# Row sums moved to ScalarE, quantizing started four blocks earlier, one reciprocal moved behind a broadcast

## The chip, the cores and the metric

One Trainium2 chip, all 8 of its cores, each running the same program on its own quarter of one of two sequences. The time is device microseconds of the slowest core, median over runs; lower is better.

## The reference

A transformer layer: an attention block and a ternary-quantized gated MLP, each between a layer norm on its input and one on its output. Cut to what matters here:

```python
x = x + _layernorm(attn(_layernorm(x)))      # x: 2 x 4096 x 2048, f32
x = x + _layernorm(ffn(_layernorm(x)))

# attn, per head of 128: q, lk are rms-normed, then rotated
def rmsnorm(x, w): return x * rsqrt(mean(x * x) + EPS) * w
entries = einsum('bcr,bcrh->bch', softmax(h @ Wc), h)   # whole sequence, blocks of 16 tokens
ck, cv  = rope(rmsnorm(entries @ Wk)), entries @ Wv     # compressed keys and values
# softmax over compressed entries and a sink, plus softmax over a window of 128, then @ Wo

# ffn: weights are replaced by sign * group mean of |w| (groups of 64), or 0
scale = mean(|w_g|); q = clip(round(w_g / scale), -1, 1); w_hat = q * scale
gu = x @ w_hat_gu.T; h = silu(gate) * up; out = rms_norm(h) @ w_hat_p.T
```

## The kernel before

Each core runs these stages one behind the other. Every engine has one in-order stream of instructions, written in the order of the Python source; waits are on semaphores that the source names.

**Casts.** Eight-MB pieces and larger of the weights are cast to bf16 in DRAM by transfers issued from POOL. A barrier (BAR0) stands behind most of them, so the compute begins at about 1176 us.

**Prefix (L495 to L550).** 32 blocks of 128 tokens of the whole sequence. For each: load (`sb_xc`), layer norm (`emit_ln`, L429), a dot product with `Wc` on VectorE (L504), Exp on ScalarE (L510), a group sum on TensorE (L513), four matmuls into `psc` and `pbB` (L532) with their evictions on VectorE (L537).

**Own tokens (L655 to L677).** 9 blocks of 128 of the core's own tokens: the same layer norm, then 16 transposes on TensorE into one bank, each copied by VectorE into `sb_xnT`.

**Heads (L888 on).** 16 heads. For each, 8 chunks of queries go through scores, softmax and the product with values (`emit_scores`, `emit_chain`), and between the chunks one step of the next head's front is run: projections (L704), rms norm and rotation (`emit_rms_rope`, L719) for q over 1024 columns and for lk over 1152.

**Output projection, second residual block (L1062 on, 8 blocks with two layer norms each), MLP, last residual block (8 blocks, one layer norm each).**

**Quantizing.** 384 steps (256 of gate/up, then 128 of the down projection, named gu and p) are spread over the stages by `pump_quant(n)` (L468), which emits n steps into all streams at that place. A step is: a transposing load issued on ScalarE's queue (L351), an AND on VectorE (L355), and, for each of two halves, a matmul (L363), a ScalarE copy (L367), a matmul (L371), a ScalarE copy (L376); the four VectorE operations of the step before (L392 to L402), and a write of its result issued from POOL (L416). Before the change 12 steps go into each of prefix blocks 10 to 31 (264 steps), 8 into each own-token block (72), and the last 48 go 2 by 2 between the chunks of heads 0, 1 and 2.

**The layer norm.** `emit_ln` takes the row sum with VectorE's reduction (L434) and the sum of squares with ScalarE's Square and its accumulator (L436); neither waits for the other. Then small VectorE operations (L442 for the mean, L444 for the mean square, L446, L448), Sqrt on ScalarE (L450), a reciprocal (L452), L453, and, where the result is wanted in bf16, ScalarE's scale and shift (L457).

**The rms norm.** `emit_rms_rope` collects the mean square of each column in one partition, `sb_row` (L733), takes Sqrt on ScalarE (L738) and the reciprocal on VectorE, both over one partition and all columns (L741), spreads the row over 128 partitions by a matmul with ones (L746, pieces of 512 columns, all through the one bank `ptrf`), and copies each piece to `sb_rsqb` (L750). The next VectorE operation (L754) needs all pieces.

Of the kernel before, what the change touches and what calls it, by code (L numbers as in the profile page):

```python
# [131 lines left out]
def build_program():  # L132
    nc = bass.Bass("TRN2", target_bir_lowering=False)
    Sc = Sched(nc)
# [119 lines left out]
    sb_row = sba("sb_row", [1, TEXT], F32, at=a); a += TEXT * 4  # L254
# [11 lines left out]
    sb_dump = sba("sb_dump", [128, D], BF16)  # L266
# [160 lines left out]
    dump_guard = []  # L427

    def emit_ln(x_ap, out_bf_ap, deps):  # L429
        nonlocal dump_guard  # L430
        sl = lnst["sl"]; lnst["sl"] ^= 1
        st = sb_stat[:, sl * 10:sl * 10 + 10]
        cons = lnst["cons"][sl]
        t_sum = Sc.op("vector", lambda e: e.reduce_sum(st[:, 0:1], x_ap, AX.X),  # L434
                      waits=deps + cons)
        t_sq = Sc.op("scalar", lambda e: e.activation(  # L436
            sb_dump[:], x_ap, AF.Square, accum_out=st[:, 1:2]),
            waits=deps + cons + dump_guard)
        dump_guard = [t_sq]
        lnst["cons"][sl] = []  # L440
        cons = lnst["cons"][sl]
        t1 = Sc.op("vector", lambda e: e.tensor_scalar(  # L442
            st[:, 2:3], st[:, 0:1], 1.0 / D, None, ALU.mult), waits=[t_sum])
        t2 = Sc.op("vector", lambda e: e.tensor_scalar(  # L444
            st[:, 3:4], st[:, 1:2], 1.0 / D, None, ALU.mult), waits=[t_sq])
        t3 = Sc.op("vector", lambda e: e.tensor_tensor(  # L446
            st[:, 4:5], st[:, 2:3], st[:, 2:3], ALU.mult), waits=[t1])
        t4 = Sc.op("vector", lambda e: e.tensor_tensor(  # L448
            st[:, 5:6], st[:, 3:4], st[:, 4:5], ALU.subtract), waits=[t2, t3])
        t5 = Sc.op("scalar", lambda e: e.activation(  # L450
            st[:, 6:7], st[:, 5:6], AF.Sqrt, bias=sb_cst[:, 0:1]), waits=[t4])
# [44 lines left out]
    for i in range(PFX):  # L496
        sl = i % 2
        t_x = x_pend.pop(i)
        if i + 1 < PFX:
# [5 lines left out]
            sb_dump[:], sb_xnbf[:, sl, :], 1.0, sb_wcrep[:], ALU.mult, ALU.mult,  # L505
            accum_out=sb_stat[:, 20:21]), waits=[t_xn] + dump_guard)
        dump_guard = [t_wc]
        if i >= 10:
            pump_quant(3)
        t_ew = Sc.op("scalar", lambda e: e.activation(  # L510
            sb_stat[:, 21:22], sb_stat[:, 20:21], AF.Exp, bias=sb_cols[:, 2:3]),
            waits=[t_wc])
        t_sm = Sc.op("tensor", lambda e: e.matmul(  # L513
            bkMS.t[0:8, 0:1], sb_patt8[:], sb_stat[:, 21:22], start=True, stop=True),
            waits=bkMS.wr_waits() + [t_ew])
# [7 lines left out]
            sb_attbf[:, 0, 1:9], sb_patt8b[:], sb_stat[:, 21:22], None, ALU.mult),  # L523
            waits=[t_ew, t_blk_g[0]] if t_blk_g[0] else [t_ew])
        t_blk_g[0] = None
        if i >= 10:
            pump_quant(3)
        ev_toks = []
        tm = None
        for q4 in range(4):  # L530
# [4 lines left out]
                waits=bnk.wr_waits() + [t_blk])  # L535
            bnk.set_writer(tm)
            te = Sc.op("vector", lambda e, q4=q4, b=bnk: e.tensor_scalar(  # L537
                sb_entsc[:, q4 * 512:(q4 + 1) * 512], b.t[0:8, 0:512],
                sb_stat[0:8, 23:24], None, ALU.mult),
                waits=bnk.rd_waits() + [t_rc] + (ent_dmas[-2:] if q4 == 0 else []))  # L540
# [14 lines left out]
        waits=ent_dmas)  # L555
# [3 lines left out]
    for kd in range(16):  # L559
        for tt in range(2):  # L560
            tm = Sc.op("tensor", lambda e, kd=kd, tt=tt: e.transpose(
                bkTB.t[:, 0:128], sb_entbf[:, tt, kd * 128:(kd + 1) * 128], sb_idbf[:]),
                waits=bkTB.wr_waits() + t_eb)
            bkTB.set_writer(tm)
            te = Sc.op("vector", lambda e, kd=kd, tt=tt: e.tensor_copy(
                sb_xnT[:, kd, tt * 128:(tt + 1) * 128], bkTB.t[:, 0:128]),
                waits=bkTB.rd_waits())
# [3 lines left out]
    def emit_ckcv(is_ck):  # L571
# [3 lines left out]
        for kd in range(16):  # L575
# [21 lines left out]
        waits=bkMS.rd_waits())  # L597
# [3 lines left out]
        waits=[t_ce])  # L601
# [117 lines left out]
    def emit_rms_rope(ncol, toff, gain_col, out_ap, deps):  # L719
# [6 lines left out]
        for nb in range((ncol + 511) // 512):  # L726
# [8 lines left out]
                waits=bkMS.rd_waits())  # L735
            bkMS.add_reader(te)
            rs_toks.append(te)
        t_sd = Sc.op("scalar", lambda e: e.activation(  # L738
            sb_row[0:1, 0:ncol], sb_row[0:1, 0:ncol], AF.Sqrt, bias=sb_cst[0:1, 1:2]),
            waits=rs_toks)  # L740
        t_rc2 = Sc.op("vector", lambda e: e.reciprocal(  # L741
            sb_row[0:1, 0:ncol], sb_row[0:1, 0:ncol]), waits=[t_sd])
        bc_toks = []
        for nb in range((ncol + 511) // 512):
            f0 = nb * 512; cw = min(512, ncol - f0)
            tm = Sc.op("tensor", lambda e, f0=f0, cw=cw: e.matmul(  # L746
                bkTF.t[:, 0:cw], sb_onesr[:], sb_row[0:1, f0:f0 + cw],
                start=True, stop=True), waits=bkTF.wr_waits() + [t_rc2])
            bkTF.set_writer(tm)
            te = Sc.op("vector", lambda e, f0=f0, cw=cw: e.tensor_copy(  # L750
                sb_rsqb[:, f0:f0 + cw], bkTF.t[:, 0:cw]), waits=bkTF.rd_waits())
            bkTF.add_reader(te)
            bc_toks.append(te)
# [561 lines left out]
```

How the kernel before makes its waits and increments, by code:

```python
                def body(eng):  # L91
                    seen = {}
                    for kind, fn, waits, tok in self.items[eng_name]:
                        for (sem, val) in waits:
                            key = id(sem)
                            if seen.get(key, 0) < val:
                                eng.wait_ge(sem, val)
                                seen[key] = val
                        inst = fn(eng)
                        if tok is not None:
                            inst.then_inc(tok[0], 16 if kind == "dma" else 1)
```

## Time and profile before

| | |
|---|---|
| median of 2 runs | 11071.47 us (11064.57 to 11078.37) |
| the profiled execution | 11051.94 us, its span 11050.3 us |
| VectorE busy | 3128.0 us, 28% of the span |
| ScalarE busy | 1925.9 us, 17% |
| TensorE matmuls busy | 3818.9 us, 35% |

The page shows one execution on the slowest core. Busy shares are means over stages that differ: the casts (to about 1176 us) keep only the transfers busy, the prefix lasts to about 3865 us, the own tokens to 4680 us, the heads to 7815 us, the output projection and the second residual block to 8628 us, the two halves of the MLP to 10925 us, the last residual block to the end. No compute engine is busy for half of the span, so what an edit is worth must be read from what waits for what in its stage.

### The profile page before, as it was taken

What the parts mean: (1) busy time and instruction counts of PE and PEld (TensorE: products, weight loads), DVE (VectorE), ACT (ScalarE), POOL (GpSimd) and SP (SyncE); (2) the same over time, 40 slices, a digit from 0 to 9 for tenths busy, and PEclk for the clock granted to TensorE, in tenths of its full rate; (3) what the DMA queues carried; (4) which work ended last, traced back from release to release, by engine and by line L of the source; (5) the groups of instructions that cost most, each with busy time, mean ns of one, the idle gap of its engine ahead of it and who ended that gap; (6) DMA issues with size and microseconds to landing.
All of it is one profiled execution on the core that took longest, in us unless ns stands there. A gap on an engine that the chain in (4) does not pass through costs nothing.

```text
span 11050.3 us, 61857 instructions; the slowest of 8 cores (11028.2 to 11050.3 us)
## 1 busy us (share of the span) xinstructions
PE 3818.9 (35%) x13190; PEld 1295.2 (12%) x13190; DVE 3128.0 (28%) x7044; ACT 1925.9 (17%) x3417; POOL 265.0 (2%) x409
## 2 busy tenths in 40 slices
PE   0000022222222222233333333333332676567752
PEld 0000000000000000011011111111110232223221
DVE  0000244444444444433433333333103100000002
ACT  0000233333333222212222222222101000000000
POOL 0000000000000000000000000000000000000000
PEclk9999999999999955555555555555665898789876
DMA  9999622222222222211110000000012454345434
GB/s 101 111 110 110 104 66 70 64 69 64 69 65 65 68 57 63 60 25 37 34 23 10 10 10 10 8 10 2 22 29 88 99 107 94 70 94 108 93 77 127
DMA packets 1226707, 691.48 MB, mean 63 GB/s; under 512 B 1085805, under 2 KB 1185526, under 8 KB 1210358
## 3 DMA queue, kind: packets, MB, share of 16 engines
q0 software_dynamic: 39776, 236.85, 13.9%
q10 hardware_dynamic: 1000448, 302.06, 13.3%
q1 hardware_dynamic: 186134, 148.62, 4.6%
q8 instruction: 133, 2.18, 0.1%
q14 instruction: 216, 1.77, 0.1%
HBM read 586.59 MB, written 270.53 MB: 78 GB/s over the span
## 4 chain that ended last, share of the span: by engine, by line
PE 27%; DMA 24%; DVE 14%; ACT 13%; another core or an unknown queue 11%; issue 10%; ACTq 1%; DVEq 1%; SPq 0%; POOL 0%; POOLq 0%
DMA sb_wt<-wbf_gu 8%; DMA sb_wsl<-whatT_gu 6%; PE pbA L1134 5%; PE pbA L1180 5%; PE pbA L704 4%; DMA sb_wt<-wbf_p 4%; ACT sb_shs L367 4%; PE ptrf L371 4%; DMA ffnsc<-sb_mtmp 3%; DVE sb_row L741 2%; PE pmisc L363 2%; PE pbA L1034 2%; ACT sb_shf L376 2%; DMA aosc<-sb_mtmp 1%
## 5 line engine op out<-in xcount | busy, mean ns | idle before, releaser
L363 PE MATMUL pmisc<-sb_absq,sb_I 128*2 128x512 bf16 x768 | 449.6, 585 | 1832.1 <-DVE sb_absq L355 1832.1
L367 ACT ACTIVATE sb_shs<-pmisc 2x512 bf16<-2x512 f32 x768 | 450.8, 587 | 2024.6 <-PE pmisc L363 2002.4
L371 PE MATMUL ptrf<-sb_shs,sb_E 2*128 2x512 bf16 x768 | 445.9, 581 | 638.7 <-ACT sb_shs L367 638.7
L1134 PE MATMUL pbA<-sb_xn2T,sb_wsl 128*128 128x512 bf16 x2048 | 544.8, 427 | 275.6 <-DMA sb_wsl<-whatT_gu 275.6
L355 DVE TENSOR_SCALAR sb_absq<-sb_wt 128x1024 uint16<-128x1024 uint16 x384 | 163.5, 426 | 1451.2 <-DMA sb_wt<-wbf_gu 882.8
L376 ACT ACTIVATE sb_shf<-ptrf 128x512 bf16<-128x512 f32 x768 | 458.6, 597 | 651.1 <-PE ptrf L371 646.8
L402 DVE SCALAR_TENSOR_TENSOR sb_what<-sb_mq,sb_ssq 128x512 bf16<-128x512 bf16 x768 | 531.4, 692 | 109.4 <-DVE sb_ssq L398 69.2
L1180 PE MATMUL pbA<-sb_hh,sb_wsl 128*128 128x512 bf16 x2048 | 509.8, 415 | 25.9 <-DMA sb_wsl<-whatT_p 23.4
L704 PE MATMUL pbA<-sb_xnT,sb_wsl 128*128 128x512 bf16 (+1 forms) x2048 | 467.7, 390 | 91.5 <-ACT sb_qf L712 50.1
L513 PE MATMUL pmisc<-sb_stat,sb_patt 128*8 128x1 f32 x64 | 6.0, 163 | 1419.0 <-ACT sb_stat L510 1419.0
L1144 PE MATMUL pbB<-sb_xn2T,sb_wsl 128*128 128x512 bf16 x2048 | 462.9, 379 | 0.0
L434 DVE TENSOR_REDUCE sb_stat<-sb_xc 128x1 f32<-128x2048 f32 x41 | 93.3, 2276 | 1245.6 <-DMA sb_xc<-xb 1240.4
L1154 DVE TENSOR_TENSOR sb_hh<-pbB,sb_evf 128x512 bf16<-128x512 f32 x128 | 88.5, 691 | 1175.1 <-PE pbB L1144 1175.1
L398 DVE TENSOR_TENSOR sb_ssq<-sb_sgq,sb_shf 128x512 uint16<-128x512 uint16 x768 | 326.5, 425 | 83.6 <-DVE sb_sgq L395 3.3
L392 DVE TENSOR_TENSOR sb_mq<-sb_absq,sb_shf 128x512 bf16<-128x512 bf16 x768 | 323.6, 421 | 41.7 <-DVE sb_what L402 1.8
L957 PE MATMUL ptrb<-sb_idbf,sb_attbf 128*128 128x128 bf16 x512 | 93.9, 285 | 695.1 <-ACT sb_attbf L944 664.9
L363 PEld LDWEIGHTS pmisc<-sb_absq,sb_I 128*2 128x2 bf16 x768 | 61.0, 79 | 2166.2 <-issue 2166.2
L1134 PEld LDWEIGHTS pbA<-sb_xn2T,sb_wsl 128*128 128x128 bf16 x2048 | 211.6, 107 | 608.2 <-issue 444.4
L1151 ACT ACTIVATE sb_evf<-pbA 128x512 f32<-128x512 f32 x128 | 76.4, 597 | 1179.5 <-PE pbA L1134 1179.5
L746 PE MATMUL ptrf<-sb_row,sb_onesr 1*128 1x512 f32 (+1 forms) x160 | 142.8, 994 | 380.2 <-DVE sb_row L741 329.6
L1180 PEld LDWEIGHTS pbA<-sb_hh,sb_wsl 128*128 128x128 bf16 x2048 | 212.8, 105 | 313.8 <-issue 115.6
L741 DVE RECIPROCAL sb_row<-sb_row 1x1024 f32<-1x1024 f32 (+1 forms) x32 | 222.1, 6941 | 83.7 <-ACT sb_row L738 83.7
(188 smaller groups left out, 4541.8 us busy)
## 6 DMA issues: line engine op xcount, KB each, us to landing
sb_wsl<-whatT_gu ACTq DMA_DIRECT2D x256, 512.0 KB, 6.3
wbf_gu<-Wgu POOLq DMA_DIRECT2D x4, 16384.0 KB, 308.0
whatT_gu<-sb_what POOLq DMA_DIRECT2D x256, 256.0 KB, 3.0
wbf_p<-Wp POOLq DMA_DIRECT2D x4, 8192.0 KB, 268.9
sb_xc<-xb SPq DMA_DIRECT2D x32, 1024.0 KB, 5.0
whatT_p<-sb_what POOLq DMA_DIRECT2D x128, 256.0 KB, 4.0
sb_xc<-xo SPq DMA_DIRECT2D x17, 1024.0 KB, 7.0
wbf_q<-Wq POOLq DMA_DIRECT2D x1, 8192.0 KB, 228.3
```

Of the source, the lines that this page charges most:

```text
L363: tm = Sc.op("tensor", lambda e, fs=fs, sl=sl: e.matmul(bkMS.t[0:2, 0:512], sb_I2[:], sb_absq[:, sl, fs:fs + 512], start=True, stop=True), ...
L367: tse = Sc.op("scalar", lambda e, ssl=ssl: e.activation(sb_shs[:, ssl, :], bkMS.t[0:2, 0:512], AF.Identity), waits=bkMS.rd_waits() + gsrin ...
L371: tex = Sc.op("tensor", lambda e, ssl=ssl: e.matmul(bkTF.t[:, 0:512], sb_E2[:], sb_shs[:, ssl, :], start=True, stop=True), waits=bkTF.wr_w ...
L376: tshf = Sc.op("scalar", lambda e, ssl=ssl: e.activation(sb_shf[:, ssl, :], bkTF.t[:, 0:512], AF.Identity), waits=bkTF.rd_waits() + shf_co ...
L392: tmq = Sc.op("vector", lambda e, fs=fs, sl=sl, ssl=ssl: e.tensor_tensor(sb_mq[:, 0, :], sb_absq[:, sl, fs:fs + 512], sb_shf[:, ssl, :], A ...
L398: tss = Sc.op("vector", lambda e, q2=q2, ssl=ssl: e.tensor_tensor(sb_ssq[:, 0, :], sb_sgq[:, 0, :], sb_shf[:, ssl, :].bitcast(U16), ALU.bi ...
L402: twh = Sc.op("vector", lambda e, fs=fs, w3=w3, q2=q2: e.scalar_tensor_tensor(sb_what[:, w3, fs:fs + 512], sb_mq[:, 0, :], 2.0, sb_ssq[:, ...
L704: last = Sc.op("tensor", lambda e, kd=kd, f0=f0, cw=cw, slab=slab, b=bank: e.matmul(b.t[:, 0:cw], sb_wsl[:, slab, kd, :], sb_xnT[:, kd, c0 ...
L741: t_rc2 = Sc.op("vector", lambda e: e.reciprocal(sb_row[0:1, 0:ncol], sb_row[0:1, 0:ncol]), waits=[t_sd])
L1134: lastg = Sc.op("tensor", lambda e, kd=kd, sl=sl, hoff=hoff, b=bg: e.matmul(b.t[:, 0:512], sb_wsl[:, sl * 2, kd, :], sb_xn2T[:, kd, hoff:h ...
L1144: lastu = Sc.op("tensor", lambda e, kd=kd, sl=sl, hoff=hoff, b=bu: e.matmul(b.t[:, 0:512], sb_wsl[:, sl * 2 + 1, kd, :], sb_xn2T[:, kd, ho ...
L1180: last = Sc.op("tensor", lambda e, kd=kd, wsrc=wsrc, b=bank: e.matmul(b.t[:, 0:512], wsrc, h_tile(kd), start=(kd == 0), stop=(kd == 63)), ...
```

## The change

Three edits.

1. In `emit_ln` the row sum is no longer a reduction on VectorE but a second ScalarE pass over the same data, an Identity activation with the accumulator, which writes its element results to `sb_dump`. It waits for the last user of `sb_dump`, as Square did, and Square now waits for it. This holds for all 65 layer norms.
2. The three `pump_quant` calls of a prefix block begin with block 6 and not with block 10. So 48 more steps stand in the prefix (312), the own-token blocks take the last 72, and the heads' calls find none left.
3. In `emit_rms_rope` the reciprocal over one partition goes; the row that is spread by the matmul is the root itself, and the operation that empties the bank into `sb_rsqb`, so far a copy, is now the reciprocal.

```diff
@@ emit_ln
-        t_sum = Sc.op("vector", lambda e: e.reduce_sum(st[:, 0:1], x_ap, AX.X),
-                      waits=deps + cons)
+        t_sum = Sc.op("scalar", lambda e: e.activation(
+            sb_dump[:], x_ap, AF.Identity, accum_out=st[:, 0:1]),
+            waits=deps + cons + dump_guard)
         t_sq = Sc.op("scalar", lambda e: e.activation(
             sb_dump[:], x_ap, AF.Square, accum_out=st[:, 1:2]),
-            waits=deps + cons + dump_guard)
+            waits=deps + cons + [t_sum])
...
@@ prefix, three times
-        if i >= 10:
+        if i >= 6:
             pump_quant(3)
...
@@ emit_rms_rope
-        t_sd = Sc.op("scalar", lambda e: e.activation(
+        t_rc2 = Sc.op("scalar", lambda e: e.activation(
             sb_row[0:1, 0:ncol], sb_row[0:1, 0:ncol], AF.Sqrt, bias=sb_cst[0:1, 1:2]),
             waits=rs_toks)
-        t_rc2 = Sc.op("vector", lambda e: e.reciprocal(
-            sb_row[0:1, 0:ncol], sb_row[0:1, 0:ncol]), waits=[t_sd])
...
-            te = Sc.op("vector", lambda e, f0=f0, cw=cw: e.tensor_copy(
+            te = Sc.op("vector", lambda e, f0=f0, cw=cw: e.reciprocal(
                 sb_rsqb[:, f0:f0 + cw], bkTF.t[:, 0:cw]), waits=bkTF.rd_waits())
```

## Rows read from the trace of the kernel before

**Rows 1.** Stages: us, busy us of each engine (instructions), PEclk, DMA share, GB/s.

```profile
1280.00:1300.00 20.00, 2.37 (x6) 0.46 (x6) 10.97 (x18) 8.13 (x9) 0.00 (x0) 1.00 0.19 61
1411.00:3760.00 2349.00, 618.34 (x1134) 97.68 (x1134) 1141.35 (x2596) 726.51 (x1155) 135.52 (x251) 1.00 0.24 66
```

**Rows 2.** The page's chain that ended last, by line.

```profile
DMA sb_wt<-wbf_gu 8%; DMA sb_wsl<-whatT_gu 6%; PE pbA L1134 5%; PE pbA L1180 5%; PE pbA L704 4%; DMA sb_wt<-wbf_p 4%; ACT sb_shs L367 4%; PE ptrf L371 4%; DMA ffnsc<-sb_mtmp 3%; DVE sb_row L741 2%; PE pmisc L363 2%; PE pbA L1034 2%; ACT sb_shf L376 2%; DMA aosc<-sb_mtmp 1%
```

**Rows 3.** Timeline, one quantizing step: start us, us, engine, line [idle before <-releaser].

```profile
2006.27 1.17 ACTq L351 DMA_TRANSPOSE sb_wt<-wbf_gu  x1
2015.08 1.17 ACTq L351 DMA_TRANSPOSE sb_wt<-wbf_gu  x1
```

**Rows 4.** Timeline, L457 in prefix blocks 3, 10, 11 and 31.

```profile
1295.00 2.09 ACT L457 ACTIVATE sb_xnbf<-sb_xc,sb_stat 128x2048 bf16<-128x2048 f32 x1 [0.62 <-DVE sb_stat L453]
...
1411.03 2.09 ACT L457 ACTIVATE sb_xnbf<-sb_xc,sb_stat 128x2048 bf16<-128x2048 f32 x1 [0.62 <-DVE sb_stat L453]
...
1522.29 2.09 ACT L457 ACTIVATE sb_xnbf<-sb_xc,sb_stat 128x2048 bf16<-128x2048 f32 x1 [0.62 <-DVE sb_stat L453]
...
3760.18 2.09 ACT L457 ACTIVATE sb_xnbf<-sb_xc,sb_stat 128x2048 bf16<-128x2048 f32 x1 [0.62 <-DVE sb_stat L453]
```

**Rows 5.** Timeline, first score matmul of heads 0, 3 and 15.

```profile
4793.18 0.40 PE L899 MATMUL psc<-sb_ckr,sb_qr 128*128 128x256 bf16 x1
...
5705.46 0.42 PE L899 MATMUL psc<-sb_ckr,sb_qr 128*128 128x256 bf16 x1
...
7741.89 0.42 PE L899 MATMUL psc<-sb_ckr,sb_qr 128*128 128x256 bf16 x1
```

**Rows 6.** Transfers: the transposing loads, count, median us from issue to landing.

```profile
sb_wt<-wbf_gu ACTq DMA_TRANSPOSE x256, 3.7
...
sb_wt<-wbf_p ACTq DMA_TRANSPOSE x128, 4.1
```

**Rows 7.** Timeline, first and eighth p step of prefix block 31.

```profile
3796.15 1.16 ACTq L351 DMA_TRANSPOSE sb_wt<-wbf_p  x1
...
3864.29 1.16 ACTq L351 DMA_TRANSPOSE sb_wt<-wbf_p  x1
```

**Rows 8.** Timeline, layer norm behind a quantizing step.

```profile
2189.30 1.90 ACT L436 ACTIVATE sb_dump<-sb_xc 128x2048 bf16<-128x2048 f32 x1
...
2191.40 0.15 DVE L444 TENSOR_SCALAR sb_stat<-sb_stat 128x1 f32<-128x1 f32 x1 [0.36 <-ACT sb_dump L436]
```

**Rows 9.** Timeline, layer norm of prefix block 3, without quantizing.

```profile
1284.54 1.89 ACT L436 ACTIVATE sb_dump<-sb_xc 128x2048 bf16<-128x2048 f32 x1
...
1289.66 2.26 DVE L434 TENSOR_REDUCE sb_stat<-sb_xc 128x1 f32<-128x2048 f32 x1
```

**Rows 10.** Line groups: busy us, mean ns | idle us before <-releasers.

```profile
L434 DVE TENSOR_REDUCE sb_stat<-sb_fo 128x1 f32<-128x2048 f32 x16 | 36.5, 2281 | 67.2 <-DMA sb_fo<-ffnsc 60.3 <-DMA sb_fo<-aosc 6.9
```

**Rows 11.** Timeline, a layer norm of the last residual block.

```profile
10944.98 1.91 ACT L436 ACTIVATE sb_dump<-sb_fo 128x2048 bf16<-128x2048 f32 x1 [12.79 <-DMA sb_fo<-ffnsc]
...
10947.43 0.15 DVE L444 TENSOR_SCALAR sb_stat<-sb_stat 128x1 f32<-128x1 f32 x1
```

**Rows 12.** Line groups: VectorE's reciprocals, and the copy out of the bank.

```profile
L741 DVE RECIPROCAL sb_row<-sb_row 1x1152 f32<-1x1152 f32 x16 | 117.5, 7341 | 42.4 <-ACT sb_row L738 42.4
...
L741 DVE RECIPROCAL sb_row<-sb_row 1x1024 f32<-1x1024 f32 x16 | 104.7, 6541 | 41.3 <-ACT sb_row L738 41.3
...
L750 DVE COPY sb_rsqb<-ptrf 128x512 f32<-128x512 f32 x64 | 44.3, 692 | 150.1 <-PE ptrf L746 150.1
...
L942 DVE RECIPROCAL sb_stat<-sb_stat 128x2 f32<-128x2 f32 x128 | 21.3, 166 | 13.8 <-DVE sb_stat L939 0.8
...
L452 DVE RECIPROCAL sb_stat<-sb_stat 128x1 f32<-128x1 f32 x65 | 10.6, 164 | 74.7 <-ACT sb_stat L450 74.7
...
L750 DVE COPY sb_rsqb<-ptrf 128x128 f32<-128x128 f32 x16 | 4.7, 292 | 18.5 <-PE ptrf L746 18.5
```

**Rows 13.** Line groups: a one-input f32 operation from SBUF to SBUF.

```profile
L1078 DVE TENSOR_SCALAR sb_fo<-sb_fo,sb_stat 128x2048 f32<-128x2048 f32 x8 | 10.8, 1346 | 0.9
```

More of the change, by code:

```diff
@@ L525, in build_program @@
         t_blk_g[0] = None
-        if i >= 10:
+        if i >= 6:
             pump_quant(3)
@@ L548, in build_program @@
         xn_cons[sl].append(t_ed)
-        if i >= 10:
+        if i >= 6:
             pump_quant(6)
```

## The prediction

> **What bounds the kernel now.** I read four views in this order.
>
> First the stages. In the 2349 us of prefix blocks 10 to 30 VectorE is busy for 1141 us and ScalarE for 727 [rows 1]: no engine is full. The stage is a chain of waits, and an edit there is worth what it adds to or takes from the chain, not what it takes from an engine's busy time.
>
> Then the chain that ended last. Its largest entry is a transposing load that a quantizing step waits for; the reciprocal L741 stands in it with 2% of the span, about all of its own busy time [rows 2, 12]. So each L741 lies on the path, and each layer norm is to be looked at by itself.
>
> Then the timeline of one quantizing step. From one transposing load's issue to the next are 8.81 us [rows 3]. The next load stands on ScalarE's queue behind the last copy of the step before, so steps don't overlap, and a ScalarE instruction put between two steps delays the next load by its whole length.
>
> Last the block and head pitches. A prefix block without quantizing takes (1411.03 - 1295.00) / 7 = 16.58 us, one with 12 steps (3760.18 - 1522.29) / 20 = 111.89 us [rows 4]: 12 steps cost 95.3 us, 7.9 each, since a little hides the block's own work. Heads 0 to 2 take 912.3 us together; heads 3 to 14, without steps, (7741.89 - 5705.46) / 12 = 169.7 each [rows 5]. So 48 steps cost 912.3 - 3 x 169.7 = 403.2 us in the heads, 8.4 each.
>
> **The change, part by part.**
>
> *The moved steps.* Four blocks go from 16.58 to 111.89 us: +381.2. From the heads 403.2 go. The 48 steps that the prefix gains are p steps, since all 256 gu steps stood in it already. Their load lands in 4.1 us where a gu load takes 3.7 [rows 6]; it is on the chain, so 48 x 0.4 = 19 us more. Bounds: 0, and the pitch of the eight p steps at the prefix's end, (3864.29 - 3796.15) / 7 = 9.73, which is 0.92 over 8.81, so 44 us [rows 3, 7]; those eight hold the switch from one weight to the other, so I take 19. All the instructions of a step move with it (the write on POOL too), each queue keeps its order, and the own-token blocks keep 8 p steps each. Block 6 begins behind 1300 us, and by 1280 the casts no longer fill the transfer engines (share 0.19) [rows 1], so no load has to wait for one. Together 381.2 + 19 - 403.2 = -3 us (-22 to +22).
>
> *The row sum on ScalarE.* One more pass like Square comes in front of Square. Square's start to the first VectorE operation that uses its sum is 2.10 us, the reading of the accumulator included [rows 8]. I price the added pass with that, bounds 1.9 (its bare activation) and 2.1. What it displaces differs by place.
>
> - Behind a quantizing step, ScalarE is the later of the two: L444 waited for Square, not for the reduction [rows 8]. So +2.10. In the new order these are prefix blocks 7 to 31, 25 of them, +52.5 us, and eight of the nine own-token blocks, +16.8. What is queued on ScalarE behind it is the next transposing load, for which VectorE's L355 and all that follows it wait.
> - In a prefix block without steps ScalarE starts Square at 1284.54, and VectorE gets to its reduction only at 1289.66, coming from the evictions of the block before with no idle time [rows 9]. Two passes are through at 1284.54 + 4.2 = 1288.7, under that cover, so the reduction goes for nothing: -2.3 us in each of blocks 3 to 6, -9.2. (The cover is 0.9 us; without it the pass would show.) Blocks 0 and 1 hide what they lose behind the load of block 2, which is still slowed by the casts; block 2 itself begins at its load, as the next kind does: +1.75.
> - Where a layer norm begins when its load lands, both engines start together. Square starts at 10944.98 and L444 runs at 10947.43, 2.45 us later, because the reduction is the longer [rows 11]; the two passes take 4.2, so +1.75. That is all 8 of the last residual block (+14.0) and the first own-token block (+1.75).
> - In the second residual block each of 8 turns has two. Of the 16 reductions on `sb_fo` 8 are here, and they waited 6.9 us for their load in all, against 60.3 for the 8 of the last block [rows 10]: only the first waits, the others come behind VectorE's copies and gain like prefix block 3, 7 x -2.3 + 1.75 = -14.4. The second norm of each turn starts with both engines on fresh data: about 8 x 2.0 = +16. Together +1.6.
>
> Sum: 52.5 + 16.8 - 9.2 + 1.75 + 1.75 + 14.0 + 1.6 = +79 us.
>
> *The reciprocal behind the broadcast.* L741 takes 6541 ns for 1024 columns and 7341 for 1152 [rows 12]: 800 ns for 128 more columns, 6.25 ns a column, and 141 ns at the start. It is by columns that it costs, and spreading 512 columns over 128 partitions takes none away: 141 + 512 x 6.25 = 3341 ns, 941 for 128. Before, a call of 1024 cost 6541 + 2 x 692 = 7925 ns; after it costs 2 x 3341 = 6682, -1.24 us. A call of 1152 cost 7341 + 2 x 692 + 292 = 9017; after 2 x 3341 + 941 = 7623, -1.39 us. The pieces go through one bank one after the other, so nothing of this overlaps, before or after. All 32 calls: 16 x 1.24 + 16 x 1.39 = -42 us. So the edit takes out a 222 us line and brings back all but the copies.
>
> No row shows a reciprocal of 128 x 512 out of PSUM. The bounds: from below, two columns of 128 partitions took 166 ns and one took 164 [rows 12]; if each further column cost 2 ns, a piece would cost 164 + 511 x 2 = 1.2 us. From above, that the same two rows mean that columns go through in pairs, 12.5 ns a pair. An f32 operation with one input from SBUF takes 1346 ns for 2048 columns, at most 0.66 ns each, while the copies out of PSUM take 692 for 512 and 292 for 128, so 1.04 for each further one [rows 12, 13]: a rate that holds in SBUF can be lost out of PSUM. Then a piece costs 141 + 512 x 12.5 = 6541 ns. I take 3341, the price on the line of three lengths that lie on it (the fixed 141 ns holds for both L741 lengths), because a difference of 2 ns between two operations of some 165 ns says little of a rate.
>
> The Trainium skill (VectorE: DVE Perf Modes, section on the perf-mode tier table, its part on why PSUM operands drop a tier) says that an operand in PSUM takes from an operation the mode that reads one tensor through both SBUF ports; by that the edit would cost what the first rival below gives. The Trainium skill (Vector Engine (DVE) Microarchitecture Reference, section 5.1) lists copy, cast, tensor_scalar and tensor_tensor as the operations with such modes, and not the reciprocal; by that it runs at the same rate from either memory. No run here shows which holds.
>
> *Sum:* -3 + 79 - 42 = +34 us. On the profiled execution's own 11051.94 that gives 11086; the median of the runs lies 19.5 us above it, so 11071.47 + 34 = 11105 us.
>
> **The rivals.** A measurement of this kernel can tell about 2%, 221 us, from no change.
>
> 1. *The reciprocal doubles out of PSUM* (slower). Each of the 64 pieces of 512 costs 3.2 us more and each of the 16 of 128 columns 0.8: +218 us, so +252 in all, 11323 us, 2.3% over. It decides for slower as soon as a piece costs about 6.1 us. For it: the 164 and 166 ns above. Against it: L741 is linear at 6.25 ns a column, and no row of more than two columns shows another rate. Chance 0.12.
> 2. *The reciprocal is cheap when 128 partitions work.* A piece at 1.2 us gives 64 x 2.1 + 16 x 0.5 = 142 us less: 10963 us, -1.0%. Chance 0.05.
> 3. *The added pass is hidden behind quantizing steps.* If the next transposing load were not behind it, 69 us fall away: 11036 us. Against it: L351 stands behind L457 on ScalarE's queue. Chance 0.07.
> 4. *The heads don't give the 403 us back*, because the first heads are slow for something else than the steps. If half stays: 11307 us. Against it: heads 3 to 14 run at one pitch, and the step count is all that tells heads 0 to 2 from them. Chance 0.03.
>
> **How the numbers follow.** The case summed above has 0.73; its own range is the p steps' bounds (-19, +25), the added pass at 1.9 instead of 2.1 (-7) and the reciprocal edit giving nothing (+42): 11079 to 11172. To hold 8 in 10 the range reaches down over rival 3: 11030 to 11172. Slower by over 2%: rivals 1 and half of 4, 0.13. Faster by over 2% needs -255 against the sum, which no two rivals give: 0.02. The rest is 0.85: no change that can be told.
>
> **What the profile after would show.** Prefix blocks 10 to 31 at a pitch of 114 us instead of 111.9, blocks 3 to 5 at 14.3; blocks 6 to 9 at 114 to 119; heads 0 to 2 at about 167 us each, as the others; the last residual block 1.75 us a turn longer. Line L741's place gone and the reciprocal into `sb_rsqb` at 3.3 us a piece, with a busy sum of about 230 us. The forecast is wrong if that piece is at 6.5 or 1.2 us, if the pitch of a block with steps doesn't move, or if p steps in blocks 6 to 9 run at 10 us or more.

## Result and the profile after

The changed kernel takes 11099.09 us (median of 33 runs) where the kernel before takes 11067.91 (32 runs taken beside them). The ratio is 1.0028, 95% interval 1.0019 to 1.0037, so +31 us (+21 to +41) where +34 was forecast: clear of noise, and far under 2%. The profiled execution took 11092.43 us, its slowest core's span is 11090.8.

The chain that ended last, by line, against [rows 2]. L741 on `sb_row` is gone, and `sb_rsqb` L749 stands in its place with the same 2%.

```profile
DMA sb_wt<-wbf_gu 8%; DMA sb_wsl<-whatT_gu 6%; PE pbA L1133 5%; PE pbA L1179 5%; PE pbA L705 4%; DMA sb_wt<-wbf_p 4%; ACT sb_shs L367 4%; PE ptrf L371 4%; DMA ffnsc<-sb_mtmp 3%; DVE sb_rsqb L749 2%; PE pmisc L363 2%; ACT sb_shf L376 2%; PE pbA L1033 2%; DMA aosc<-sb_mtmp 1%
```

Line groups (busy us, mean ns of one | idle before, and what ended it), against [rows 12].

```profile
L749 DVE RECIPROCAL sb_rsqb<-ptrf 128x512 f32<-128x512 f32 x64 | 214.9, 3357 | 229.9 <-PE ptrf L745 229.9
...
L749 DVE RECIPROCAL sb_rsqb<-ptrf 128x128 f32<-128x128 f32 x16 | 15.3, 957 | 18.8 <-PE ptrf L745 18.8
...
L443 DVE TENSOR_SCALAR sb_stat<-sb_stat 128x1 f32<-128x1 f32 x65 | 9.8, 151 | 1459.5 <-ACT sb_dump L434 1459.5
```

A piece of 128 x 512 out of PSUM takes 3357 ns where 3341 was worked out, one of 128 columns 957 where 941 was; together 230.2 us. The third row shows the other edit: the first small VectorE operation of each of the 65 layer norms now waits for ScalarE's row sum.

The stage of prefix blocks 10 to 30 (us; busy us and instructions of PE, PEld, DVE, ACT, POOL; granted clock, DMA share, GB/s), against the second row of [rows 1].

```profile
1805.00:4212.00 2407.00, 618.48 (x1134) 97.69 (x1134) 1099.71 (x2583) 768.29 (x1197) 150.93 (x252) 1.00 0.24 65
```

58 us longer (some of it drift between the two executions, as the table below shows), with VectorE's busy time down by 42 us and ScalarE's up by the same: the work moved from one engine to the other, no engine is full, and the stage is still a chain of waits.

The timeline at L458, which was L457, in prefix blocks 3, 6, 11 and 31, against [rows 4], and the first score matmul of heads 0, 3 and 15, against [rows 5].

```profile
1300.99 2.09 ACT L458 ACTIVATE sb_xnbf<-sb_xc,sb_stat 128x2048 bf16<-128x2048 f32 x1 [0.62 <-DVE sb_stat L454]
...
1343.78 2.09 ACT L458 ACTIVATE sb_xnbf<-sb_xc,sb_stat 128x2048 bf16<-128x2048 f32 x1 [0.62 <-DVE sb_stat L454]
...
1920.50 2.09 ACT L458 ACTIVATE sb_xnbf<-sb_xc,sb_stat 128x2048 bf16<-128x2048 f32 x1 [0.62 <-DVE sb_stat L454]
...
4212.24 2.09 ACT L458 ACTIVATE sb_xnbf<-sb_xc,sb_stat 128x2048 bf16<-128x2048 f32 x1 [0.62 <-DVE sb_stat L454]
...
5256.16 0.40 PE L898 MATMUL psc<-sb_ckr,sb_qr 128*128 128x256 bf16 x1
...
5760.21 0.42 PE L898 MATMUL psc<-sb_ckr,sb_qr 128*128 128x256 bf16 x1
...
7767.17 0.42 PE L898 MATMUL psc<-sb_ckr,sb_qr 128*128 128x256 bf16 x1
```

A block without steps takes (1343.78 - 1300.99) / 3 = 14.3 us, one with steps (4212.24 - 1920.50) / 20 = 114.6; the four blocks that gained steps, 6 to 9, take 458.4 in the median of the cores, also 114.6 each. Heads 0 to 2 take 504.0 together, 168.0 each, and heads 3 to 14 take (7767.17 - 5760.21) / 12 = 167.2 each.

### The profile page after: what moved, and what is told of

It reads as the page before. It is cut to its first block, busy times and chain, and to the rows that moved or that the text cites. A ratio compares the mean times of both kernels' runs of the same rounds, so it can differ in the third digit from the quotient of the medians.

```text
span 11090.8 us, 61970 instructions; the slowest of 8 cores (11074.7 to 11090.8 us)
## 1 busy us (share of the span) xinstructions
PE 3800.2 (34%) x13190; PEld 1291.8 (12%) x13190; DVE 2943.8 (27%) x6947; ACT 2054.6 (19%) x3547; POOL 265.0 (2%) x409
## 4 chain that ended last, share of the span: by engine, by line
PE 27%; DMA 24%; ACT 14%; DVE 12%; another core or an unknown queue 11%; issue 10%; ACTq 1%; DVEq 1%; SPq 0%; POOLq 0%; POOL 0%
DMA sb_wt<-wbf_gu 8%; DMA sb_wsl<-whatT_gu 6%; PE pbA L1133 5%; PE pbA L1179 5%; PE pbA L705 4%; DMA sb_wt<-wbf_p 4%; ACT sb_shs L367 4%; PE ptrf L371 4%; DMA ffnsc<-sb_mtmp 3%; DVE sb_rsqb L749 2%; PE pmisc L363 2%; ACT sb_shf L376 2%; PE pbA L1033 2%; DMA aosc<-sb_mtmp 1%
## 5 line engine op out<-in xcount | busy, mean ns | idle before, releaser
L376 ACT ACTIVATE sb_shf<-ptrf 128x512 bf16<-128x512 f32 x768 | 458.6, 597 | 652.2 <-PE ptrf L371 644.3
L355 DVE TENSOR_SCALAR sb_absq<-sb_wt 128x1024 uint16<-128x1024 uint16 x384 | 163.6, 426 | 1355.9 <-DMA sb_wt<-wbf_gu 888.6
L749 DVE RECIPROCAL sb_rsqb<-ptrf 128x512 f32<-128x512 f32 (+1 forms) x80 | 230.2, 2877 | 248.6 <-PE ptrf L745 248.6
L705 PEld LDWEIGHTS pbA<-sb_xnT,sb_wsl 128*128 128x128 bf16 x2048 | 199.7, 110 | 354.9 <-issue 243.7
```

Source lines behind the costliest of these rows:

```text
L376: tshf = Sc.op("scalar", lambda e, ssl=ssl: e.activation(sb_shf[:, ssl, :], bkTF.t[:, 0:512], AF.Identity), waits=bkTF.rd_waits() + shf_co ...
L705: last = Sc.op("tensor", lambda e, kd=kd, f0=f0, cw=cw, slab=slab, b=bank: e.matmul(b.t[:, 0:cw], sb_wsl[:, slab, kd, :], sb_xnT[:, kd, c0 ...
L749: te = Sc.op("vector", lambda e, f0=f0, cw=cw: e.reciprocal(sb_rsqb[:, f0:f0 + cw], bkTF.t[:, 0:cw]), waits=bkTF.rd_waits())
```

## The experiments

Each ratio is against the kernel before, run beside the experiment on the same chip. Chips and executions differ by 1% and more in a stage: blocks 10 to 30 take 2349.4 us in the kernel before and 2372.2 in e3, where their code is the same. So stages are compared between runs made side by side, as e1 to e4 were (the last four rows). There e3, which edits only the heads, is the reference for the prefix, and e1 the one for the heads. Stage lengths worked out from the traces, medians of the eight cores, us; a block counts from its last ScalarE activation (L457) to that of the next, and of the two residual blocks seven turns are counted.

| kernel | blocks 3-5 | 6-9 | 10-30 | own-token | heads 0-2 | heads 3-14 | second residual | last residual |
|---|---|---|---|---|---|---|---|---|
| before | 49.9 | 66.1 | 2349.4 | 671.6 | 912.4 | 2035.8 | 194.6 | 109.5 |
| after | 42.8 | 458.4 | 2407.9 | 688.0 | 504.2 | 2007.0 | 190.1 | 122.0 |
| e1, sum only | 42.8 | 56.9 | 2418.6 | 695.8 | 908.8 | 2038.6 | 190.1 | 121.6 |
| e2, move only | 49.9 | 448.0 | 2392.2 | 676.6 | 511.5 | 2040.8 | 194.3 | 112.0 |
| e4, selective | 43.1 | 453.2 | 2385.8 | 675.0 | 503.7 | 2009.5 | 178.3 | 109.8 |
| e3, reciprocal only | 50.0 | 66.1 | 2372.2 | 676.4 | 905.8 | 2008.2 | 193.9 | 109.4 |

**e1: the row sum alone.** Edit, on the kernel before:

```diff
-        t_sum = Sc.op("vector", lambda e: e.reduce_sum(st[:, 0:1], x_ap, AX.X),
-                      waits=deps + cons)
+        t_sum = Sc.op("scalar", lambda e: e.activation(
+            sb_dump[:], x_ap, AF.Identity, accum_out=st[:, 0:1]),
+            waits=deps + cons + dump_guard)
...
-            waits=deps + cons + dump_guard)
+            waits=deps + cons + [t_sum])
```

> The kernel before with the row sum on ScalarE and nothing else. By the prices of the prediction: 21 prefix blocks behind quantizing steps (11 to 31) and eight own-token blocks at +2.10 us (+60.9), eight prefix blocks without steps before them (3 to 10) at -2.3 (-18.4), block 2 and the first own-token block +1.75 each, the last residual block +14.0, the second +1.6: together +62 us, ratio 1.0056. If the added pass is hidden behind quantizing steps (rival 3) the 61 us fall away: ratio 1.0001. The profile tells them apart by the pitch of prefix blocks 10 to 31: 114.0 us against 111.9.

Measured: 1.006 (1.0044 to 1.0075), +67 us. Against e3, which leaves these stages alone, blocks 10 to 30 are 46.4 us longer, 2.2 for each of 21 norms; the eight own-token blocks 19.4; blocks 3 to 9 are 16.4 shorter, 2.3 each; the last residual block 12.2 longer for seven turns. Rival 3 falls: the pass behind steps shows in full.

**e2: the moved steps alone.** Edit, on the kernel before, at three places:

```diff
-        if i >= 10:
+        if i >= 6:
             pump_quant(3)
```

> The kernel before with quantizing steps from prefix block 6 instead of 10 and nothing else. By the prediction -3 us (-22 to +22), ratio 0.9997: four blocks go from 16.6 to 111.9 us (+381), 48 p steps land 0.4 us later each (+19), heads 0 to 2 give 403 us back. If the heads were slow for another reason than the steps (rival 4, half stays): +199 us, ratio 1.018.

Measured: 1.0015 (1.0006 to 1.0024), +17 us. Against e3: blocks 6 to 9 +381.9, blocks 10 to 30 +20.0, heads 0 to 2, against e1, -397.3. So the heads give back what was forecast, and rival 4 falls. Of the +20 only half are the p steps: blocks 27 to 30, where p steps now stand, take 115.9 us each where blocks 11 to 26 of the same execution take 113.3, so +10; the rest is 0.5 us in each block of gu steps, which the edit leaves as they were. Block 31, up to the first own-token norm, takes 174.5 against 170.5. By the stages that the edit changes the move costs 381.9 + 10 + 4 - 397.3 = -1 us; the time says +17 (+7 to +27). What lies between the two is in stages that the edit leaves alone and stays open; the stage of the MLP differs by as much from one profiled execution to the next.

**e3: the reciprocal alone.** Edit, on the kernel before:

```diff
-        t_rc2 = Sc.op("vector", lambda e: e.reciprocal(
-            sb_row[0:1, 0:ncol], sb_row[0:1, 0:ncol]), waits=[t_sd])
...
-            te = Sc.op("vector", lambda e, f0=f0, cw=cw: e.tensor_copy(
+            te = Sc.op("vector", lambda e, f0=f0, cw=cw: e.reciprocal(
```

> The kernel before with the reciprocal behind the broadcast and nothing else. By the prediction -42 us, ratio 0.9962: 64 pieces of 512 columns at 3.34 us and 16 of 128 at 0.94 take the place of 32 calls of 6.54 and 7.34 us and 80 copies of 0.69 and 0.29, all of it on the chain of waits. If some of it lies beside other work, the gain is smaller, down to none: ratio 1.000.

Measured: 0.9958 (0.9942 to 0.9974), -47 us. Heads 3 to 14 are 30.4 us shorter than in e1, 2.5 a head, where the two norms of a head were to give 2.63: nearly all of it lies on the path.

The three alone give 67 + 17 - 47 = +37 us, against +31 (21 to 41) together. But they should not simply add: the moved steps turn four blocks from a gain of 2.3 into a loss of 2.1, +18 us that no single edit has, so about +55 was to be expected. With intervals of 10 to 18 us to either side on each of the three, 55 and 31 can't be told apart.

**e4: the sum on ScalarE only where VectorE is the later engine.** Edit, on the changed kernel:

```diff
+    def emit_ln(x_ap, out_bf_ap, deps, sum_v=False):   # sum_v: reduce_sum on VectorE
...
+        t_xn, _, _ = emit_ln(sb_xc[:, sl, :], ..., sum_v=i < 3 or i > 6)   # prefix
+        t_xn, _, _ = emit_ln(sb_xc[:, sl, :], ..., sum_v=True)             # own tokens
+        t_xn2, _, _ = emit_ln(sb_x2[:, sl, :], ..., sum_v=True)
+        _, st, t7 = emit_ln(sb_fo2[:], None, [t_f], sum_v=True)
```

> The changed kernel with the row sum on ScalarE only where VectorE comes to the layer norm later than ScalarE (prefix blocks 3 to 6, and the first norm of each turn of the second residual block), and on VectorE everywhere else. If the price of the added pass depends on which engine is the later one, as predicted, the losses (+60 to +90) go and the gains stay: 4 x -2.3 and 7 x -2.3 (-25), with the moved steps -3 and the reciprocal -42: -70 us against the kernel before, ratio 0.9937. If the added pass costs the same wherever it stands, there is nothing to gain from the choice: about -45, ratio 0.996, less a price for the 12 places that keep it, +25: 0.998.

Measured: 0.996 (0.9948 to 0.9972), -44 us. The second residual block is 15.6 us shorter than in e3 in seven turns, so a first norm gains 2.2 there, and blocks 3 to 5 keep their 6.9: the gain and the loss of one and the same pass are told apart by place. The time alone does not decide: its interval, -58 to -31, reaches neither the -70 nor the rival's -22 (0.998). Where the missing 26 us are is not shown (the MLP, with no edit in it, took 42 us longer here than in e3 in the profiled executions). If the moved steps cost here the +17 of e2, where -3 stood in the sum, that is 20 of them; by this run's own stages, counted as in e2, they cost +1.

**e5: the pass twice.** Edit, on the changed kernel: the activation behind `t_sum` is issued a second time, with `waits=[t_sum]`.

> The changed kernel with the row sum's pass on ScalarE done twice in every layer norm. By the prices of the prediction a second pass costs another 2.1 us wherever ScalarE is the later engine: 33 places behind quantizing steps (+69), block 2, the first own-token block, the last residual block (8) and the 8 second norms of the second residual block (+38); where VectorE comes later only what the cover doesn't hide, 2.1 - 0.9 = 1.2 us, in prefix blocks 3 to 6 and 7 norms (+13). Together +120 over the changed kernel: ratio to the kernel before 1.0028 + 0.0108 = 1.0136. The pitch of prefix blocks 11 to 31 grows by 2.1 us, that of blocks 3 to 6 by 1.2. If the pass behind steps were hidden (rival 3), 69 us less: 1.0074.

Measured: 1.0117 (1.0075 to 1.016). Over the changed kernel that is +0.0089, 99 us, where 120 were expected, and the interval holds both (its lower end all but reaches the 1.0074 of rival 3, so the stages decide). Stages against e9, which has them unchanged and ran beside it (medians of the cores): blocks 10 to 30 take 2474.0 us against 2429.3, so 2.1 for each of 21 norms; blocks 3 to 5 take 45.5 against 42.8, 0.9 each where 1.2 was expected; the last residual block 136.6 against 121.8 and the second 204.8 against 190.6 in seven turns, 2.1 and 2.0 a turn. Of the latter the second norm alone explains all: from the residual add to its last activation 10.33 us against 8.24, while a first norm, from the last copy of the turn before to the scaling of `sb_fo`, takes 1.84 in both. So the cover in front of the first norms there hides a second pass wholly, which I had priced at 1.2.

Why the cover in a plain block is what it is, from the timeline of the changed kernel, prefix block 3, against [rows 9]: both passes are through at 1297.01, the reading of the accumulator included, and VectorE comes out of its last eviction (L538) at 1298.11. Cover 1.1 us, so a third pass shows 2.1 - 1.1 = 1.0.

```profile
1292.93 1.89 ACT L434 ACTIVATE sb_dump<-sb_xc 128x2048 bf16<-128x2048 f32 x1
...
1295.01 1.91 ACT L437 ACTIVATE sb_dump<-sb_xc 128x2048 bf16<-128x2048 f32 x1
...
1297.38 0.73 DVE L538 TENSOR_SCALAR sb_entsc<-pbB,sb_stat 8x512 f32<-8x512 f32 x1
1298.04 0.13 DVE L443 TENSOR_SCALAR sb_stat<-sb_stat 128x1 f32<-128x1 f32 x1
```

**e6 and e8: the transposing loads on SP's queue.** Edit, e6 on the changed kernel; e8 also keeps `reduce_sum` on VectorE:

```diff
-        "wt": ("scalar", 3), "gslab": ("scalar", 2), "pslab": ("scalar", 2),
+        "wt": ("sync", 3), "gslab": ("scalar", 2), "pslab": ("scalar", 2),
```

> The changed kernel with the transposing loads of the quantizing steps issued from SP's queue instead of ScalarE's. A load then waits for its slot alone (the last L395 of two steps before) and not for the last copy of the step before on ScalarE: in the timeline of a step of the kernel before that is 2015.08 - 13.23, 1.85 us earlier, so a step takes 7.0 us instead of 8.8 and 384 steps give back about 700 us: ratio 1.0028 - 0.063 = 0.940. If the loads need ScalarE's order for another reason (the copies are what the chain waits for), nothing changes: 1.003. Rival 3 (the layer norm's added pass costs because the next load stands behind it on ScalarE's queue) is tested by the pair with e8: if that is the only reason, the row sum on ScalarE costs no more than about +10 us here; if the pass is on the path by VectorE's queue too (the next L355 stands behind the layer norm's own operations), +70 to +80 us.

> As e6, the transposing loads on SP's queue, but with the row sum left on VectorE as in the kernel before. If the added pass costs by ScalarE's DMA queue alone, the same as e6 within 10 us (0.940). If it costs because the layer norm's chain stands ahead of the next L355 on VectorE's queue too, e6 stays 70 to 80 us above this one: about 0.933.

Measured: e6 0.9426 (0.9392 to 0.946), e8 0.938 (0.9337 to 0.9423); the medians are 63 us apart (the two intervals leave some 60 to either side on that), and the stages that the sum touches add up to about 70. Blocks 10 to 30 take 2028.3 us in e6 and 1983.4 in e8 (medians of the cores): 2.1 for each of 21 norms, where it was 2.2 with the loads on ScalarE's queue (e1 against e3). The timeline says why. First the changed kernel, a layer norm between two steps, against [rows 8].

```profile
2027.97 0.60 ACT L376 ACTIVATE sb_shf<-ptrf 128x512 bf16<-128x512 f32 x1 [0.88 <-PE ptrf L371]
...
2028.46 1.90 ACT L434 ACTIVATE sb_dump<-sb_xc 128x2048 bf16<-128x2048 f32 x1
...
2030.54 1.91 ACT L437 ACTIVATE sb_dump<-sb_xc 128x2048 bf16<-128x2048 f32 x1
...
2032.65 0.15 DVE L445 TENSOR_SCALAR sb_stat<-sb_stat 128x1 f32<-128x1 f32 x1 [1.94 <-ACT sb_dump L437]
...
2035.47 2.09 ACT L458 ACTIVATE sb_xnbf<-sb_xc,sb_stat 128x2048 bf16<-128x2048 f32 x1 [0.62 <-DVE sb_stat L454]
2035.54 1.16 ACTq L351 DMA_TRANSPOSE sb_wt<-wbf_gu  x1
2037.66 2.29 DVE L505 SCALAR_TENSOR_TENSOR sb_dump<-sb_xnbf,sb_wcrep 128x2048 bf16<-128x2048 bf16 x1 [2.29 <-ACT sb_xnbf L458]
...
2039.88 0.42 DVE L355 TENSOR_SCALAR sb_absq<-sb_wt 128x1024 uint16<-128x1024 uint16 x1
```

L355 starts as soon as VectorE is out of L505, with no idle time: it waits for the layer norm's own result, `sb_xnbf`, through L505, and not for the load, which was issued 4.3 us earlier and landed 3.1 us after its issue, 1.2 us ahead of L355. At the first step of blocks 12 to 30, on all cores, loads landed 0.8 to 1.5 us ahead of L355. The same stretch of the kernel before, then in e6, then in e8:

```profile
2188.81 0.60 ACT L376 ACTIVATE sb_shf<-ptrf 128x512 bf16<-128x512 f32 x1 [0.88 <-PE ptrf L371]
...
2194.29 1.16 ACTq L351 DMA_TRANSPOSE sb_wt<-wbf_gu  x1
...
2198.64 0.42 DVE L355 TENSOR_SCALAR sb_absq<-sb_wt 128x1024 uint16<-128x1024 uint16 x1
```

```profile
1829.03 1.15 SPq L351 DMA_TRANSPOSE sb_wt<-wbf_gu  x1
...
1830.46 0.60 ACT L376 ACTIVATE sb_shf<-ptrf 128x512 bf16<-128x512 f32 x1 [0.88 <-PE ptrf L371]
...
1830.96 1.90 ACT L434 ACTIVATE sb_dump<-sb_xc 128x2048 bf16<-128x2048 f32 x1
...
1840.16 2.29 DVE L505 SCALAR_TENSOR_TENSOR sb_dump<-sb_xnbf,sb_wcrep 128x2048 bf16<-128x2048 bf16 x1 [2.29 <-ACT sb_xnbf L458]
...
1842.38 0.42 DVE L355 TENSOR_SCALAR sb_absq<-sb_wt 128x1024 uint16<-128x1024 uint16 x1
```

```profile
1825.54 0.29 DVE L395 TENSOR_SCALAR sb_sgq<-sb_wt 128x512 uint16<-128x512 uint16 x1
...
1825.96 1.17 SPq L351 DMA_TRANSPOSE sb_wt<-wbf_gu  x1
...
1827.39 0.60 ACT L376 ACTIVATE sb_shf<-ptrf 128x512 bf16<-128x512 f32 x1 [0.88 <-PE ptrf L371]
...
1837.21 0.42 DVE L355 TENSOR_SCALAR sb_absq<-sb_wt 128x1024 uint16<-128x1024 uint16 x1
```

From the last copy of a step (L376) to L355: 2198.64 - 2188.81 = 9.83 in the kernel before and 11.91 in the changed one, with the load on ScalarE's queue; 9.82 in e8 and 11.92 in e6, with it on SP's. The price is 2.1 with the load on either queue, and in e6 the load had been issued 13 us before L355. What the queue does cost is inside a block: in e8 the load leaves 0.1 us after VectorE's last read of its slot (L395) has ended and before the last copy L376 starts, and the distance from one L355 to the next is 6.6 us where it was 8.8 (medians of all gu steps).

**e9: the reciprocal on few columns.** The squares are summed by tokens into 8 or 9 columns of 128 partitions, root and reciprocal run on these few columns, and a diagonal matrix times ones spreads the result again. Edit, on the changed kernel, shortened (waits and the wrapper of each operation are left out, as are most of the lines it replaces; `sb_diag` lies where `sb_row` lies, `sb_ones128` is 128 x 128 of ones):

```diff
+        for b in range(n):                                # n = ncol // 128
+            tm = e.matmul(bkMS.t[:, b:b + 1], sb_dump[:, b * 128:(b + 1) * 128], sb_onesc[:])
+        t_sd = e.activation(sb_rs[:, 0:n], bkMS.t[:, 0:n], AF.Sqrt,
+                            bias=sb_cst[:, 1:2], scale=1.0 / HD)
+        t_ri = e.reciprocal(sb_rs[:, 0:n], sb_rs[:, 0:n])
+        for b in range(n):
+            e.tensor_scalar(sb_diag[:, b * 128:(b + 1) * 128], sb_idbf[:], sb_rs[:, b:b + 1],
+                            None, ALU.mult)
...
-                bkTF.t[:, 0:cw], sb_onesr[:], sb_row[0:1, f0:f0 + cw],
+                bkTF.t[:, 0:cw], sb_ones128[:], sb_diag[:, f0:f0 + cw],
...
-            te = e.reciprocal(sb_rsqb[:, f0:f0 + cw], bkTF.t[:, 0:cw])
+            te = e.tensor_copy(sb_rsqb[:, f0:f0 + cw], bkTF.t[:, 0:cw])
```

> The changed kernel with the reciprocal of the q and k norms taken where it has few columns: the sums of squares go into 8 or 9 columns of 128 tokens (one small matmul per 128 tokens), square root and reciprocal run on 128 x 8 or 128 x 9, and a diagonal matrix (8 or 9 products of 128 columns with the identity) with an f32 matmul of ones spreads the result. If a reciprocal costs by columns (6.25 ns each) and each is on the path, 64 x (3.36 - 0.69) + 16 x (0.96 - 0.29) = 182 us go with the pieces, the row copies and the square root over 1024 columns go too (about 3.5 us a call), the small matmuls and the products come (about 3 us a call): -180 us against the changed kernel, ratio 1.0028 - 0.016 = 0.987. If half of the reciprocal lies beside other work, about 0.995.

Measured: 0.9772 (0.9732 to 0.9812), some -285 us against the changed kernel where -180 was expected; heads 0 to 14 are 253 us shorter than in e6, which has them unchanged, 16.9 each. Line group of its reciprocal, then the timeline of a norm over 1152 columns from the squares to the product, first e9, then the changed kernel:

```profile
L744 DVE RECIPROCAL sb_rs<-sb_rs 128x9 f32<-128x9 f32 x16 | 3.4, 216 | 59.5 <-ACT sb_rs L740 59.5
...
6992.03 1.15 ACT L728 ACTIVATE sb_dump<-sb_qf 128x1152 bf16<-128x1152 f32 x1
...
6995.45 0.21 DVE L744 RECIPROCAL sb_rs<-sb_rs 128x9 f32<-128x9 f32 x1 [2.92 <-ACT sb_rs L740]
6995.77 1.85 DVE L748 TENSOR_SCALAR sb_diag<-sb_idbf,sb_rs 128x128 f32<-128x128 bf16 x9
...
6996.79 2.05 PE L754 MATMUL ptrf<-sb_diag,sb_ones 128*128 128x512 f32 x2 [3.09 <-DVE sb_diag L748]
...
7004.26 1.42 DVE L763 SCALAR_TENSOR_TENSOR sb_qs<-sb_qf,sb_cols,sb_rsqb 128x1152 bf16<-128x1152 f32 x1
```

```profile
7000.06 1.15 ACT L722 ACTIVATE sb_dump<-sb_qf 128x1152 bf16<-128x1152 f32 x1
...
7008.12 2.04 PE L745 MATMUL ptrf<-sb_row,sb_onesr 1*128 1x512 f32 x2 [3.16 <-ACT sb_row L739]
...
7021.57 1.42 DVE L753 SCALAR_TENSOR_TENSOR sb_qs<-sb_qf,sb_cols,sb_rsqb 128x1152 bf16<-128x1152 f32 x1
```

21.51 us against 12.23. Of the 9.3 us between them the pieces give 2 x 2.67 + 0.67 = 6.0. My price was short on the rest, 3.3 where about 0.5 stood for each norm. All of it lies ahead of the first matmul that spreads: 8.06 us after the squares begin in the changed kernel, 4.76 in e9. Only four of the nine products stand there (6995.77 to 6996.79), the others lie under the matmul, and three turns of matmul and row copy through one bank are gone.

**e10, e11, e12: put together, and one slot more.** e10 is the changed kernel with the edits of e4, e6 and e9. e11 adds a third slot for the loaded weights; e12 is e11 with `i >= 10` again.

```diff
+    wts = [sb_wt[:, 0, :], sb_wt[:, 1, :], sb_wt3[:]]    # sb_wt3: 128 x 1024 bf16
...
+        ws = wtn[0]; wtn[0] = (ws + 1) % 3
...
-            out=sb_wt[:, sl, :], in_=src, transpose=True),
-            waits=cast_tok + qcons[sl] + BAR0)
+            out=wts[ws], in_=src, transpose=True),
+            waits=cast_tok + qcons[ws] + BAR0)
```

> The changed kernel with what the runs so far gave put together: the loads of the quantizing steps on SP's queue (e8: 0.938 with the row sum on VectorE), the row sum on ScalarE only where VectorE comes later (prefix blocks 3 to 6: -7 us, the first norms of the second residual block: -16), and the reciprocal on 8 or 9 columns (-269 us in the heads, e9 against the changed kernel). The three lie in stages of their own, so they add: 0.938 - 0.002 - 0.024 = 0.912. If one of them only uncovers another wait, 0.92 or more.

> e10 with a third slot for the loaded weights. In e8 a load takes its slot when the step before last has done its second L395 (2006.38), is issued at 2006.80, and L355 of its step runs at 2009.94: 3.1 us in which VectorE has 1.94 us idle. With a slot more the load is there early and the step is as long as VectorE's nine operations (2009.94 to 2014.36, 4.4 us) instead of 6.5 to 7.0: about 2.2 us a step over 384 steps, less what a layer norm's start hides: -700 us, ratio 0.912 - 0.063 = 0.85. If two transposing loads under way share one rate and each lands so much later, nothing: 0.912.

> e11 with quantizing steps from prefix block 10 again, as in the kernel before, so that 48 steps go back to the heads. By the prediction's bookkeeping (a step costs in the heads what it costs in the prefix) no difference to e11 beyond +-20 us. If steps in the heads still wait behind the head's own instructions on each queue (8.4 us each in the kernel before) while those in the prefix now take 4.4, 48 x 4 = +190 us: e11 + 0.017.

Measured: e10 0.9092 (0.9067 to 0.9118), e11 0.8533 (0.8511 to 0.8555), e12 0.8505 (0.8484 to 0.8526), with 9467.77 us the fastest. The gains add. In e11 one step's L355, here L362, follows the other's at VectorE's own pace, 4.33 us, without idle time:

```profile
2028.40 0.42 DVE L362 TENSOR_SCALAR sb_absq<-sb_wt 128x1024 uint16<-128x1024 uint16 x1
...
2032.73 0.42 DVE L362 TENSOR_SCALAR sb_absq<-sb_wt 128x1024 uint16<-128x1024 uint16 x1
```

and its chain of work has VectorE's step operations where the load of `sb_wt` stood:

```profile
DMA sb_wsl<-whatT_gu 7%; PE pbA L1152 6%; PE pbA L1198 6%; PE pbA L717 5%; DMA ffnsc<-sb_mtmp 4%; DVE sb_ssq L405 3%; DVE sb_mq L399 2%; DVE sb_what L409 2%; PE pbA L1052 2%; DMA aosc<-sb_mtmp 2%; PE ptrf L763 2%; DVE sb_sgq L402 1%; PE ptrf L378 1%; ACT sb_shs L374 1%
```

With the 48 steps back in the heads, e12 is 27 us below e11, with intervals that overlap, and not 190 above it. As in the kernel before, steps in the heads are no dearer than in the prefix: heads 0 to 2 take 660.7 us in e12 and 451.2 in e11 (medians), 4.4 for each of 48 steps, and blocks 6 to 9 take 66.5 and 296.3, 4.8 for each.

## Why the prediction was right, and where it was not

**The moved steps** (forecast -3, bounds -22 to +22). In the changed kernel blocks 6 to 9 grow by 392.3, of which four norms at 2.2 are the other edit's: 383.5 against 381.2. The heads give 408.2 back, of which 7.2 is the reciprocal's: 401.0 against 403.2. The p steps cost 11 us against 19: blocks 27 to 30 take 116.9 us each, blocks 11 to 26 of the same execution 114.13. Together -6. Alone (e2) the move measured +17 (+7 to +27), inside the bounds and above the value taken, though by stages it came to -1.

**The row sum** (forecast +79). By the stages of the changed kernel, with the forecast in brackets: 25 norms behind steps at the 2.2 of e1, 55 (52.5), 16.4 in the eight own-token blocks (16.8), 4 x -2.4 = -9.5 in blocks 3 to 6 (-9.2), 8/7 of 12.5 = 14.3 in the last residual block (14.0). From the first pass to the norm's last activation the first own-token norm goes from 4.04 to 5.74 us, +1.7 (1.75), and that of block 2 from 5.21 to 7.02, +1.8 (1.75). In the second residual block a first norm gains 2.4 (forecast 2.3; from 4.23 to 1.84 us), that of the first turn costs 1.9 (1.75), and a second norm costs 1.8, from 6.48 to 8.24, where 2.0 stood: both engines start together there as in the last residual block, and 1.75 was the price by the prediction's own reading. That is -0.8 in all (+1.6). Together +79.

A layer norm that begins when its data lands, against [rows 11], goes from 2.45 to 4.20 us, +1.75:

```profile
10972.86 1.91 ACT L434 ACTIVATE sb_dump<-sb_fo 128x2048 bf16<-128x2048 f32 x1 [13.08 <-DMA sb_fo<-ffnsc]
...
10977.06 0.15 DVE L445 TENSOR_SCALAR sb_stat<-sb_stat 128x1 f32<-128x1 f32 x1 [1.94 <-ACT sb_dump L437]
```

**The carrier of that price was wrong.** The step said that a ScalarE instruction put between two steps delays the next load, and that L355 waits for it; rival 3 priced what would be left if the load weren't behind the norm. The first half is so: the load leaves 5.48 us after the last copy in the kernel before and 7.57 in the changed one. The second half is not, and the number was right for another reason: the norm's result goes through VectorE's L504 (L505 after), which stands ahead of L355 on VectorE's queue, and the load is in 1.2 us before that. With the loads on another queue (e6, e8) the price stayed at 2.1. So rival 3 was rejected rightly, but its condition was met in e6 and its 69 us did not come. I had read who issues the load and not what L355 came behind. The reverse was not run: with the norm's result out of L355's way and the load where it is, L355 would by these rows wait for the load, which is late by the same 2.1.

**The reciprocal** (forecast -42). 16 heads at 2.4 us give 38 in the changed kernel; alone it gave 47 (29 to 64). Rivals 1 and 2 fall by one row: 3357 ns a piece, not 6541 and not 1200. The Trainium skill (VectorE: DVE Perf Modes, section on the perf-mode tier table, on why PSUM operands drop a tier) says that a PSUM operand takes the two-port mode away; here nothing was lost, 0.5% over the price worked out for SBUF. The Trainium skill (Vector Engine (DVE) Microarchitecture Reference, section 5.1), which lists the operations that have such modes and not the reciprocal, is the one that the trace bears out. The 164 and 166 ns for one and two columns were no sign of pairs: with 128 partitions the two pieces lie on 6.25 ns a column, (3357 - 957) / 384, and 157 ns at the start, which gives 163 and 170 for one and two columns and 213 for nine, where 128 x 9 took 216.

**The sum.** By stages -6 + 79 - 38 = +35, against +34 forecast and +31 (21 to 41) measured. That the forecast came within 3 us is in part luck: run alone, the parts measured +67 where +62 was expected, +17 where -3 was, and -47 where -42 was, and no run can hold the sum to better than 10 us. The MLP, with no edit in it, takes 2291 to 2333 us in the profiled executions of e1 to e4 (medians of the cores, from the last norm of the second residual block to the first output), which is why single stages are trusted here only where they repeat over many blocks.

## What to carry to other kernels

Price an operation moved to another engine place by place: the same pass of 2.1 us cost 2.1 where that engine was the later one, 1.7 to 1.8 where both began together, and gained 2.3 where the other engine came late. Before naming the wait that carries a price, look what the next consumer came behind (here the instruction ahead of it on its own engine, with no idle time), since that decides which edit would take the price away. And when a transfer stands in the chain with the largest share, ask what holds its issue: here it was the queue it was issued from and the number of slots, worth some 6% each, while the edits of this change traded a few tens of us.

## What the runs showed of the hardware

A reciprocal costs by its columns: 6.25 ns each with one partition out of SBUF (6541 and 7341 ns for 1024 and 1152 columns) and with 128 out of PSUM (957 and 3357 ns for 128 and 512). At the start come 141 ns with one partition and 157 with 128.

A DMA issue on ScalarE's queue did not wait for the end of the activation ahead of it: L351 was issued at 2035.54, 0.07 us after L458 began its 2.09 us.

The transposing loads landed sooner from SP's queue than from ScalarE's. Median us from issue to landing, the changed kernel, then e8:

```profile
sb_wt<-wbf_gu ACTq DMA_TRANSPOSE x256, 3.8
...
sb_wt<-wbf_p ACTq DMA_TRANSPOSE x128, 4.1
```

```profile
sb_wt<-wbf_gu SPq DMA_TRANSPOSE x256, 3.2
...
sb_wt<-wbf_p SPq DMA_TRANSPOSE x128, 3.3
```

There the p steps' excess is nearly gone too: blocks 27 to 30 take 94.97 us each in e8 where blocks 11 to 26 take 94.34, against 116.9 and 114.13 in the changed kernel. Why the loads land sooner from SP's queue was not tried.
